# Wide attention by pairs of heads on the row halves, with value projections in three fp32r terms

## The chip, the cores and the metric

The kernel runs on the eight cores of one Trainium2 chip. Each core holds one sequence of 512 tokens with 128 features and runs eight stages one after another on it. The metric is the device time in microseconds (us) of the slowest core.

## What is computed

Only the third stage, the "wide" attention, changes. For a normalised input x (512 x 128) with 16 heads of width 64:

```python
def _L0_attn_b_ref(x, kernel, WO):
    q = jnp.einsum('bsm,hmd->bhsd', x, kernel[0])
    k = jnp.einsum('bsm,hmd->bhsd', x, kernel[1])
    v = jnp.einsum('bsm,hmd->bhsd', x, kernel[2])
    scale = jnp.float32(1.0 / (d * d * h))
    scores = jnp.einsum('bhsd,bhtd->bhst', q, k) * scale
    attn = jax.nn.softmax(scores, axis=-1)
    out = jnp.einsum('bhst,bhtd->bhsd', attn, v)
    out = jnp.transpose(out, (0, 2, 3, 1)).reshape(b, s, d * h)
    return jnp.einsum('bsf,fm->bsm', out, WO[0])
...
x = x + _L0_attn_b_ref(_layernorm(x, axis=-1), L0_attn_b_kernel, L0_attn_b_WO)
```

All is float32. The fast matmul type fp32r keeps only part of the mantissa, so where precision matters a number is split into a first part (rounded to fp32r) and a second part (the rest), and products are made in several terms.

## The kernel before

The program has one instruction stream for each engine; semaphores alone order them against each other. `wide_attention` (line 1372) works on 8 pairs of heads. Each engine runs through the same steps: step s holds the exponentials of pair s, the maxima of pair s+1, the value products and the sums of pair s-1, and the projections of q and k for pair s+2. Inside a step there are four places, u = 0 to 3.

- **Projections** (L1703): three fp32r matmuls of 128x512 for q and three for k of a pair. ScalarE copies the first part out of PSUM, one head at a time (L1524, 64 rows), and copies it a second time to other rows (L1530). VectorE subtracts to get the second part (L1607).
- **Maxima**: eight matmuls a step (L1715), each one query tile of one head against 512 keys over all 128 rows, the two parts of q stacked above each other. VectorE takes the row maximum of each (L1612, 128x512). TensorE transposes the eight columns of maxima (L1728), VectorE casts them (L1620, `maxT`) and a DMA of SyncE (L1504) puts them as an extra row of `q_am`.
- **Exponentials**: for each of eight (head, key tile) units two matmuls into one of two banks: L1743 over 128 rows and L1744 over 65 rows, the last of which subtracts the maximum. ScalarE does the exponential (L1545).
- **Value products** (L1758): float32 matmuls, two heads side by side on the column halves, at each u. The exponentials are also summed over the key tiles by GpSimd (L1492 to L1496), for the last head by VectorE.
- **Sums and division**: a matmul with ones (L1774) sums over the partitions; ScalarE copies the sums (L1550); four transposes turn them (L1783); VectorE takes the reciprocal of 8 numbers in each partition (L1624); 8 small matmuls spread them again (L1791); ScalarE copies the value product out (L1556) and VectorE multiplies (L1630).
- **Values** (L1691): one float32 matmul for each tile and half of the heads. **Output** (L1801): four matmuls for each pair, from step 6 on.

At the start of the stage GpSimd makes the norm's factor (L764), VectorE applies it (L769) and GpSimd sets constants (L1512, L1514). The order of the engines' work is written out by hand in the loops over `step` and `u`.

## Time and profile before

| | us |
|---|---|
| median of two runs | 494.93 (493.98 and 495.87) |
| the profiled execution | 493.97 |
| its span, first to last instruction (core 6) | 492.2 |
| spans of the eight cores | 484.9 to 492.2 |

The profile is of the slowest core. Its time is 1.8 us more than its span. Matmuls are pipelined: the next one starts before the one ahead has ended, so on TensorE start-to-start distances are read and not durations. DMA share and GB/s end a row of windows. PEclk is the granted TensorE clock, 1.00 for 2.4 GHz and 0.50 for 1.2 GHz. A row "x4" merges instructions that follow each other; a float32 matmul stands in it as two.

### The profile page before, as it was taken

How to read it: one execution, taken by the hardware profiler on the slowest of the kernel's cores; microseconds unless marked ns; L12 is line 12 of the kernel's file. 1: busy time of each engine (PE TensorE's matmuls, PEld its weight loads, DVE VectorE, ACT ScalarE, POOL GpSimd, SP SyncE). 2: the span in 40 equal slices, each digit the busy share in tenths (PEclk: the TensorE clock that was granted, in tenths of full speed). 3: DMA queues.
4: the chain of work that ended last, by engine and by line, in shares of the span. 5: the costliest groups of instructions: out<-in, count | busy, mean ns of one | idle time of the engine just before them, and what ended most of it. 6: DMA issues, size and time to landing. Idle time of an engine off the chain costs nothing.

```text
span 492.2 us, 6321 instructions; the slowest of 8 cores (484.9 to 492.2 us)
## 1 busy us (share of the span) xinstructions
PE 425.2 (86%) x2210; PEld 239.4 (49%) x2210; DVE 304.2 (62%) x716; ACT 264.7 (54%) x490; POOL 131.2 (27%) x104
## 2 busy tenths in 40 slices
PE   5788784986778999999997768999999869999984
PEld 2465542785444555556554227954433245443332
DVE  3551369975586666665223999448898044789803
ACT  2353259541667687665431756234877524477740
POOL 3710075313016564465421762010000021000001
PEclk8755597889799999999998968996699998559998
DMA  4410250000000000000002000000000000000000
GB/s 101 102 19 3 45 128 0 1 1 2 0 0 2 1 0 2 1 2 2 0 1 68 8 2 0 1 0 1 3 2 1 1 0 0 3 1 2 1 1 21
DMA packets 14430, 6.50 MB, mean 13 GB/s; under 512 B 9056, under 2 KB 13792, under 8 KB 14400
## 3 DMA queue, kind: packets, MB, share of 16 engines
q1 hardware_dynamic: 13728, 4.66, 4.1%
q0 software_dynamic: 672, 1.45, 1.3%
q8 instruction: 18, 0.29, 0.2%
q14 instruction: 12, 0.10, 0.1%
HBM read 5.71 MB, written 0.26 MB: 12 GB/s over the span
## 4 chain that ended last, share of the span: by engine, by line
PE 68%; DVE 21%; ACT 5%; issue 2%; POOL 2%; DMA 1%; DVEq 0%; ACTq 0%; POOLq 0%
PE banks L597 10%; PE banks L664 6%; PE banks L1758 6%; DVE ffn_gate L1080 4%; PE banks L545 3%; PE banks L1715 3%; PE banks L1743 3%; PE banks L1744 3%; DVE ffn_cand L1057 3%; PE banks L1169 3%; PE banks L1703 3%; PE banks L1175 2%; PE banks L673 2%; DVE ffn_top L1055 2%; PE banks L1801 2%
## 5 line engine op out<-in xcount | busy, mean ns | idle before, releaser
L464 DVE TENSOR_REDUCE attn_rowmax<-banks 128x1 f32<-128x512 f32 x128 | 81.3, 681 | 14.1 <-PE banks L597 13.7
L409 ACT ACTIVATE attn_probs<-banks 128x512 f32<-128x512 f32 x128 | 67.7, 602 | 23.9 <-PE banks L604 23.8
L764 POOL TENSOR_TENSOR norm_rstd<-norm_var_eps,power 128x4 f32<-128x4 f32 x8 | 9.1, 1141 | 230.8 <-DVE norm_var_eps L757 230.8
L1612 DVE TENSOR_REDUCE wide_rowmax<-banks 128x1 f32<-128x512 f32 x64 | 43.9, 691 | 32.1 <-PE banks L1715 31.5
L597 PE MATMUL banks<-attn_k_rows,attn_q_rows 64*128 64x512 f32 x128 | 62.4, 570 | 0.6 <-DVE attn_rowmax L464 0.4
L604 PE MATMUL banks<-attn_q_rows,attn_k_rows 64*128 64x512 f32 x128 | 58.8, 537 | 0.9 <-ACT attn_probs L409 0.9
L1545 ACT ACTIVATE wide_probs<-banks 128x512 f32<-128x512 f32 x64 | 36.8, 596 | 31.4 <-PE banks L1744 29.2
L597 PEld LDWEIGHTS banks<-attn_k_rows,attn_q_rows 64*128 64x128 f32 x128 | 26.2, 233 | 34.1 <-issue 22.6
L1492 POOL TENSOR_TENSOR wide_part_sums<-wide_probs 128x512 f32<-128x512 f32 x15 | 19.1, 1273 | 66.4 <-ACT wide_probs L1545 66.4
L1758 PE MATMUL banks<-wide_probs,wide_v 128*64 128x512 f32 x128 | 34.3, 616 | 0.0
L664 PE MATMUL banks<-attn_probs,spread_v_one 128*32 128x512 f32 x256 | 33.7, 616 | 0.0
L960 POOL TENSOR_TENSOR ffn_pair<-ffn_sim 128x2048 f32<-128x2048 f32 x8 | 30.1, 3777 | 4.7 <-ACT ffn_sim L991 4.7
L1169 PEld LDWEIGHTS banks<-ffn_diag,ffn_gate 128*128 128x128 f32 x256 | 29.7, 193 | 3.5 <-issue 2.0
L1169 PE MATMUL banks<-ffn_diag,ffn_gate 128*128 128x128 f32 x256 | 30.1, 276 | 1.1 <-DVE ffn_gate L1088 1.1
L1715 PE MATMUL banks<-wide_k_aa,wide_q_ab 128*128 128x512 f32 x64 | 27.0, 429 | 4.1 <-ACT wide_k_aa L1530 1.5
L1080 DVE SCALAR_TENSOR_TENSOR ffn_gate<-ffn_pair,ffn_best,ffn_gate 128x512 f32<-128x512 f32 x32 | 29.3, 971 | 0.0
L604 PEld LDWEIGHTS banks<-attn_q_rows,attn_k_rows 64*128 64x128 f32 x128 | 24.7, 216 | 8.4 <-issue 5.0
L1743 PE MATMUL banks<-wide_q_ab,wide_k_aa 128*128 128x512 f32 x64 | 26.4, 412 | 0.5 <-ACT wide_probs L1545 0.5
L1744 PE MATMUL banks<-wide_q_am,wide_k_b 65*128 65x512 f32 x64 | 25.3, 396 | 0.0
L1157 PE MATMUL banks<-ffn_xnT,ffn_w_wg 128*128 128x512 f32 x16 | 12.4, 866 | 15.0 <-DVE ffn_mlp_silu L1108 15.0
L732 PE MATMUL banks<-ident 128*128 128x512 f32 x30 | 18.6, 743 | 4.0 <-POOL ident L1882 1.5
L1016 ACT ACTIVATE ffn_gate<-ffn_pair,ffn_neg_best 128x512 f32<-128x512 f32 x32 | 20.4, 707 | 0.0
(251 smaller groups left out, 796.3 us busy)
## 6 DMA issues: line engine op xcount, KB each, us to landing
wide_w_q_whole<-in_L_attn_b_kernel_dram SPq DMA_DIRECT2D x1, 512.0 KB, 4.3
wide_w_k_whole<-in_L_attn_b_kernel_dram SPq DMA_DIRECT2D x1, 512.0 KB, 6.9
wide_w_wv<-in_L_attn_b_kernel_dram SPq DMA_DIRECT2D x1, 512.0 KB, 7.2
wide_w_wo<-in_L_attn_b_WO_dram SPq DMA_DIRECT2D x2, 256.0 KB, 7.0
lin_w_w<-in_L_ffn_W_dram SPq DMA_DIRECT2D x2, 256.0 KB, 3.8
attn_q_rows<-attn_maxT SPq DMA_DIRECT2D x32, 2.0 KB
x<-in_L_attn_a_x_dram SPq DMA_DIRECT2D x1, 256.0 KB, 3.6
ffn_w_wq<-in_L_ffn_Wq_dram SPq DMA_DIRECT2D x1, 256.0 KB, 4.5
```

The lines of the kernel that those rows point to most:

```text
L409: act.activation(probs[:, slot, first:first + SEQ], ps_exp[(UNITS * step + unit) % 3], ACT.Exp, scale=D ** -0.5).then_inc(exp_done, 1)
L464: dve.tensor_reduce(rowmax[:, step % 2, u:u + 1], bank, AX.X, ALU.max).then_inc(max_done, 1)
L597: return pe.matmul(bank, q[:, tile(unit)], k, start=True, stop=True)
L604: return pe.matmul(bank, k[:, tile(unit)], q, start=True, stop=True)
L664: last = pe.matmul(pv_banks[group][32 * j:32 * (j + 1), :], lhs, probs[:, slot, SEQ * kt:SEQ * (kt + 1)], start=(kt == 0), stop=(kt == TIL ...
L1080: dve.scalar_tensor_tensor(gate[:, b, h, :], pair[:, n, h].rearrange("p a k -> p (a k)"), best[:, n, h, TOP - 1:TOP], gate[:, b, h, :], AL ...
L1169: last = pe.matmul(ps_gate[b][:, P * c:P * (c + 1)], gate[:, b, h, P * c:P * (c + 1)], diag[:, b, h, :], start=(h == 0), stop=(h == PK_HEA ...
L1612: dve.tensor_reduce(rowmax[:, pair % 2, unit:unit + 1], ps_max[unit % 2], AX.X, ALU.max)\
L1715: pe.matmul(ps_max[unit % 2], q_ab[:, pair % SLOTS, h, tile(t)], k_aa[:, pair % SLOTS, h, :], start=True, stop=True).then_inc(max_full, 1)
L1743: pe.matmul(bank, k_aa[:, pair % SLOTS, h, keys], q_ab[:, pair % SLOTS, h, :], start=True, stop=False)
L1744: pe.matmul(bank, k_b1[:, pair % SLOTS, h, keys], q_am[:, pair % SLOTS, h, :], start=False, stop=True)\
L1758: last = pe.matmul(ps_pv[D * j:D * (j + 1), :], v[:, kt, D * head:D * (head + 1)], probs[:, pair % 2, j, SEQ * kt:SEQ * (kt + 1)], start=( ...
```

## The change

A pair of heads now lies on the 128 partitions, head 0 on rows 0 to 63 and head 1 on rows 64 to 127. Score matmuls use one row half each, in turn. The exponentials' scores are four terms (first x first, first x second, second x first, and minus the maximum, in which 64 rows hold one row that counts); the maxima's scores use only first x first. ScalarE no longer copies parts twice. A maximum is taken over both heads at once (128 x 2 x 512), from one pair of banks. The sums are divided where they stand, on all 128 partitions: a reciprocal of 256 columns, twice a step (128 columns, four times, for the last pair). The value weights are split too, and the value projection has three fp32r terms. GpSimd sets its constants after the normalisation and not during it.

```diff
-        self.wv = sb("wv", [P, HEADS, self.D], F32)
+        self.parts = {n: sb(f"{n}_parts", [P, 2, HEADS, self.D], F32R) for n in "qkv"}
...
+        ps_max = program.banks[:, 0:2 * SEQ]
+        ps_heads_max = [s.ps() for h in range(2)]
...
+            sp.wait_ge(minus_set, 3)
...
-            pool.wait_ge(norms.rstd_done, 1)
-            pool.memset(k_b1[D:D + 1, :, :, :].bitcast(F32), -1.0).then_inc(minus_set, 1)
+            pool.wait_ge(xn_done, TILES)
+            pool.memset(max_rows[:].bitcast(F32), 0.0).then_inc(minus_set, 1)
+            pool.memset(minus[:].bitcast(F32), 0.0).then_inc(minus_set, 1)
+            pool.memset(ones[:], 1.0).then_inc(ones_set, 1)
+            pool.wait_ge(w_a_done, 3)
+            pool.tensor_tensor(parts["v"][:, 1], weights.whole["v"][:], parts["v"][:, 0].bitcast(F32), ALU.subtract)\
+                .then_inc(w_v_done, 1)
...
-            def copy_first_part(n, pair, h):
-            def copy_sums(pair):
-            def copy_out(pair):
+                act.activation(part_a[n][:, pair % SLOTS, :], bank_of(n, pair), ACT.Copy).then_inc(a_done[n], 1)
...
+            def maxima(pair, t):
+                dve.wait_ge(max_full, TILES * pair + t + 1)
+                dve.tensor_reduce(rowmax[:, pair % 2, :, t], ps_max.rearrange("p (h k) -> p h k", h=2),
+                                  AX.X, ALU.max).then_inc(max_done, 1)
...
+            def invert_sums(pair, tiles):
+                bank = ps_last_sums if pair == LAST else ps_sums
+                columns = slice(P * tiles.start, P * tiles.stop)
+                dve.wait_ge(sums_full, pair + 1)
+                if pair:
+                    dve.wait_ge(normed_done, TILES * pair)
+                dve.reciprocal(rsum[:, columns], bank[:, columns]).then_inc(rsum_done, tiles.stop - tiles.start)
...
+            for step in range(PAIRS):
+                for u in range(TILES):
+                    if max_unit_at(step, u) is not None:
+                        maxima(*max_unit_at(step, u))
+                    if u < 2 and step + 2 < PAIRS:
+                        second_part("qk"[u], step + 2)
+                    if u == 2 and step + 1 < PAIRS:
+                        max_row(step + 1)
+                    if u in (1, 2) and step:
+                        invert_sums(step - 1, slice(2 * (u - 1), 2 * u))
+                    if u == 3 and step:
+                        normalise(step - 1, slice(0, TILES))
...
+                for xp, wp in ((0, 0), (1, 0), (0, 1)):
+                    if wp:
+                        pe.wait_ge(w_v_done, 1)
+                    last = pe.matmul(v_bank(n), xnT_part[:, xp, tile(kt)],
+                                     parts["v"][:, wp, heads, :].rearrange("p h d -> p (h d)"),
+                                     start=(xp + wp == 0), stop=(wp == 1))
...
+                for h in range(2):
+                    last = pe.matmul(ps_heads_max[h], part_a["q"][rows(h), pair % SLOTS, tile(t)],
+                                     part_a["k"][rows(h), pair % SLOTS, :], start=True, stop=True)
...
             def turn_maxima(pair):
-                pe.wait_ge(max_done, UNITS * (pair + 1))
+                pe.wait_ge(max_done, TILES * (pair + 1))
...
+            def scores_for_exp(pair, kt):
+                unit = 2 * (pair * TILES + kt)
+                if unit:
+                    pe.wait_ge(exp_done, unit)
+                for n, (k, q) in enumerate((("a", "a"), ("a", "b"), ("b", "a"), ("max", "max"))):
+                    for h in range(2):
+                        last = pe.matmul(ps_exp[h], left, right, start=(n == 0), stop=(n == 3))
...
-            def turn_sums(pair):
-            def spread_reciprocals(pair):
```

How the order moves, at two places. First TensorE, before, around the start of step 5: maxima's scores (L1715) and exponentials' scores (L1743, L1744) alternate, then the value product (L1758) of u = 0; ahead of them the spreading of the reciprocals (L1791) that ends step 4.

```order
L1783 MATMUL banks<-ident,wide_sumT 128x128 x4
...
L1791 MATMUL banks<-ident,wide_rsum 64x128 x8
L1715 MATMUL banks<-wide_k_aa,wide_q_ab 128x512
L1743 MATMUL banks<-wide_q_ab,wide_k_aa 128x512
L1744 MATMUL banks<-wide_q_am,wide_k_b 128x512
L1715 MATMUL banks<-wide_k_aa,wide_q_ab 128x512
...
L1758 MATMUL banks<-wide_probs,wide_v 64x512 x2
L1703 MATMUL banks<-wide_xnT_part,wide_w_q_parts 128x512 x3
```

The same engine now, u = 1 and 2 of such a step: scores of both heads (L1713, four terms of two, then L1689 for the maxima), value product (L1730), sums (L1744), projection of k (L1676), and the turn of the maxima (L1695).

```order
L1689 MATMUL banks<-wide_k_a,wide_q_a 128x512 x2
L1730 MATMUL banks<-wide_probs,wide_v 64x512 x2
L1744 MATMUL banks<-wide_part_sums,wide_ones 64x512 x2
L1676 MATMUL banks<-wide_xnT_part,wide_w_k_parts 128x512 x3
L1713 MATMUL banks<-wide_q_a,wide_k_a 128x512 x2
L1713 MATMUL banks<-wide_q_b,wide_k_a 128x512 x2
L1713 MATMUL banks<-wide_q_a,wide_k_b 128x512 x2
L1713 MATMUL banks<-wide_max_rows,wide_minus 128x512 x2
L1689 MATMUL banks<-wide_k_a,wide_q_a 128x512 x2
L1730 MATMUL banks<-wide_probs,wide_v 64x512 x2
L1695 MATMUL banks<-ident,wide_rowmax 8x128
```

The turning and the spreading of the sums are gone, and each `x2` is a pair on the two row halves (or, for L1730 and L1744, column halves).

Second, VectorE before, over the end of one step and the whole of the next one's maxima: reciprocal of 8 columns, second parts (L1607), the maxima (L1612).

```order
L1624 RECIPROCAL wide_rsum<-banks 128x8
L1607 TENSOR_TENSOR wide_k_b<-banks,wide_k_aa 64x512 x2
L1612 TENSOR_REDUCE wide_rowmax<-banks 128x1 x3
L1630 TENSOR_TENSOR wide_normed<-banks,wide_outT 128x512
L1612 TENSOR_REDUCE wide_rowmax<-banks 128x1 x5
L1607 TENSOR_TENSOR wide_q_ab<-banks,wide_q_ab 64x512
L1620 CAST wide_maxT<-banks 8x128
```

VectorE now, from u = 1 of a step to u = 3: the second part of k (L1571), half of the sums inverted (L1592), the last maximum of the next pair (L1576), the cast (L1584), the other half.

```order
L1571 TENSOR_TENSOR wide_k_b<-banks,wide_k_a 128x512
L1592 RECIPROCAL wide_rsum<-banks 128x256
L1576 TENSOR_REDUCE wide_rowmax<-banks 128x2
L1584 CAST wide_maxT<-banks 8x128
L1592 RECIPROCAL wide_rsum<-banks 128x256
L1576 TENSOR_REDUCE wide_rowmax<-banks 128x2
L1598 TENSOR_TENSOR wide_normed<-banks,wide_rsum 128x512
```

A reciprocal of 256 columns now stands between the second part of k and the last maximum of the next pair, and another one behind the cast.

## Rows read from the trace of the kernel before

**Rows 1.** The page's head, and each engine's busy time over 14 us of step 5.
```profile
span 492.2 us, 6321 instructions; the slowest of 8 cores (484.9 to 492.2 us)
...
211.00:225.00 14.00, 14.00 (x73) 7.88 (x71) 9.24 (x15) 10.19 (x19) 7.68 (x7) 1.00 0.00 0
```
**Rows 2.** Timeline of TensorE in step 5: start us, duration us.
```profile
211.04 0.50 PE L1715 MATMUL banks<-wide_k_aa,wide_q_ab 128*128 128x512 f32 x1
211.38 0.39 PE L1743 MATMUL banks<-wide_q_ab,wide_k_aa 128*128 128x512 f32 x1
...
212.87 1.08 PE L1758 MATMUL banks<-wide_probs,wide_v 128*64 128x512 f32 x4
213.88 0.98 PE L1703 MATMUL banks<-wide_xnT_part,wide_w_q_parts 128*128 128x512 f32 x3
214.70 0.40 PE L1715 MATMUL banks<-wide_k_aa,wide_q_ab 128*128 128x512 f32 x1
...
222.63 0.60 PE L1783 MATMUL banks<-ident,wide_sumT 128*128 128x128 f32 x4
...
224.07 1.04 PE L1791 MATMUL banks<-ident,wide_rsum 128*64 128x128 f32 x16
225.05 0.50 PE L1715 MATMUL banks<-wide_k_aa,wide_q_ab 128*128 128x512 f32 x1
```
**Rows 3.** Timeline of TensorE in the sixth stage, narrow attention on row halves.
```profile
361.42 0.49 PE L597 MATMUL banks<-attn_k_rows,attn_q_rows 64*128 64x512 f32 x1
361.43 0.49 PE L604 MATMUL banks<-attn_q_rows,attn_k_rows 64*128 64x512 f32 x1
361.76 0.39 PE L597 MATMUL banks<-attn_k_rows,attn_q_rows 64*128 64x512 f32 x1
```
**Rows 4.** Groups of VectorE, shapes apart: count, busy us, mean ns, idle before.
```profile
L1612 DVE TENSOR_REDUCE wide_rowmax<-banks 128x1 f32<-128x512 f32 x64 | 43.9, 691 | 32.1 <-PE banks L1715 31.5
L1607 DVE TENSOR_TENSOR wide_q_ab<-banks,wide_q_ab 64x512 fp32r<-64x512 f32 x16 | 11.0, 690 | 2.8 <-ACT wide_q_ab L1524 2.4
L1620 DVE CAST wide_maxT<-banks 8x128 fp32r<-8x128 f32 x8 | 2.2, 278 | 2.8 <-PE banks L1728 2.7
L477 DVE RECIPROCAL attn_rsum<-banks 128x16 f32<-128x16 f32 x8 | 2.0, 246 | 23.3 <-PE banks L673 23.3
L1624 DVE RECIPROCAL wide_rsum<-banks 128x8 f32<-128x8 f32 x8 | 1.7, 208 | 18.9 <-PE banks L1783 18.9
L1072 DVE RECIPROCAL ffn_zinv<-ffn_zsum 128x4 f32<-128x4 f32 x8 | 1.4, 178 | 0.3
```
**Rows 5.** A group of ScalarE from the page: count, busy us, mean ns, idle before.
```profile
L1545 ACT ACTIVATE wide_probs<-banks 128x512 f32<-128x512 f32 x64 | 36.8, 596 | 31.4 <-PE banks L1744 29.2
```
**Rows 6.** A small DMA: count, KB, us from issue to landing.
```profile
attn_w_bv<-in_L_attn_b_b_qkv_dram SPq DMA_DIRECT2D x1, 0.5 KB, 2.2
```
**Rows 7.** The normalised tiles of the wide stage: min/median/max ns, first and last start.
```profile
L769 DVE TENSOR_SCALAR wide_xn<-x,norm_mean_var,norm_rstd x4: 328/1452/2759, 120.1 to 123.1; 128x128 f32<-128x128 f32 x4
```
**Rows 8.** Timeline of the wide stage's start: start us, duration us.
```profile
120.16 2.65 POOL L1512 MEMSET wide_k_b<- 1x3072 f32 x1
...
125.26 1.65 PE L1703 MATMUL banks<-wide_xnT_part,wide_w_q_parts 128*128 128x512 f32 x3 [1.41 <-DVE wide_xnT_part L1641]
...
137.34 0.27 PE L1728 MATMUL banks<-ident,wide_rowmax 128*8 128x128 f32 x1 [0.79 <-DVE wide_rowmax L1612]
...
141.88 0.46 PE L1743 MATMUL banks<-wide_q_ab,wide_k_aa 128*128 128x512 f32 x1
```
**Rows 9.** Timeline of VectorE at the wide stage's end.
```profile
263.06 0.75 DVE L1675 TENSOR_TENSOR x<-x,banks 128x256 f32<-128x256 f32 x2 [1.32 <-PE banks L1801]
```
**Rows 10.** Windows of two us: PE, PEld, DVE, ACT, POOL busy (count), PEclk.
```profile
128.00:130.00 2.00, 2.00 (x4) 0.73 (x3) 0.26 (x1) 1.72 (x4) 0.00 (x0) 0.50 0.00 0
...
438.00:440.00 2.00, 2.00 (x11) 0.78 (x13) 2.00 (x5) 1.56 (x4) 0.00 (x0) 0.50 0.00 1
442.00:444.00 2.00, 2.00 (x17) 0.61 (x13) 1.85 (x4) 1.81 (x4) 0.00 (x0) 1.00 0.00 0
```

More of the change, by code:

```diff
@@ new lines, in _ @@
+            max_row(0)
+            second_part("q", 1)
+            second_part("k", 1)
+            maxima(1, 0)
+            for step in range(PAIRS):
+                for u in range(TILES):
+                    if max_unit_at(step, u) is not None:
+                        maxima(*max_unit_at(step, u))
+                    if u < 2 and step + 2 < PAIRS:
+                        second_part("qk"[u], step + 2)
[5 more added lines that the diff above has]
+                        normalise(step - 1, slice(0, TILES))
@@ L1679, in _ @@
+            for t in range(TILES):
+                invert_sums(LAST, slice(t, t + 1))
+                normalise(LAST, slice(t, t + 1))
+                if t == 2:
+                    add_out(0)
+            add_out(1)
         @s.tensor
@@ L1761, in weigh_values @@
+                for h in range(2):
+                    head = 2 * pair + h
+                    last = pe.matmul(pv_bank(pair)[rows(h), :], v[:, kt, D * head:D * (head + 1)],
+                                     probs[:, pair % 2, h, kt, :], start=(kt == 0), stop=(kt == TILES - 1))
                 if kt == TILES - 1:
@@ L1766, in add_sums @@
                 pe.wait_ge(ones_set, 1)
[L1767 to L1774 removed]
+                pe.wait_ge(part_done, 2 * (pair + 1))
+                if pair:
+                    pe.wait_ge(rsum_done, TILES * pair)
+                else:
+                    pe.wait_ge(v_done, 3)
@@ L1775, in add_sums @@
+                for h in range(2):
+                    last = pe.matmul(ps_sums[rows(h), :], ones[:], part_sums[:, pair % 2, h, :],
                                      start=True, stop=True)
                 last.then_inc(sums_full, 1)
-            def turn_sums(pair):
-                pe.wait_ge(sumT_done, pair + 1)
-                if pair + 2 < PAIRS:
-                    pe.wait_ge(maxT_done, pair + 3)
-                for t in range(TILES):
-                    last = pe.transpose(ps_misc[:, tile(t)], sumT[:, tile(t)], ident[:])
-                last.then_inc(sums_turned, 1)
@@ new lines, in project_out @@
+            def project_out(pair, tiles):
+                if pair == 0:
+                    pe.wait_ge(b_done["q"], PAIRS)
+                    pe.wait_ge(b_done["k"], PAIRS)
+                    pe.wait_ge(v_done, 2 * FIRST_V)
+                for t in tiles:
+                    pe.wait_ge(normed_done, TILES * pair + (t + 1 if pair == LAST else TILES))
+                    last = pe.matmul(ps_y[t // 2][:, tile(t % 2)], normed[:, pair, tile(t)], wo[:, pair, :],
+                                     start=(pair == 0 and t % 2 == 0),
+                                     stop=(pair == LAST and t % 2 == 1))
+                    if pair == LAST:
+                        last.then_inc(y_full, 1)
@@ L1815, in _ @@
             projection("k", 0)
[L1816 to L1843 removed]
+            scores_for_max(0, 0)
@@ new lines, in _ @@
+            projection("q", 1)
+            scores_for_max(0, 1)
+            projection("k", 1)
+            scores_for_max(0, 2)
+            pe.wait_ge(w_a_done, 3)
+            values(0)
+            scores_for_max(0, 3)
+            values(1)
+            turn_maxima(0)
+            scores_for_max(1, 0)
+            pe.wait_ge(minus_set, 4)
+            for step in range(PAIRS):
+                for u in range(TILES):
+                    scores_for_exp(step, u)
+                    if max_unit_at(step, u) is not None:
+                        scores_for_max(*max_unit_at(step, u))
+                    if step:
+                        weigh_values(step - 1, u)
+                    if u == 2 and step + 1 < PAIRS:
+                        turn_maxima(step + 1)
+                    if step == LAST and u:
+                        weigh_values(LAST, u - 1)
+                    if u == 1 and step:
@@ L1864 @@
+                    if step == PAIRS - 2:
+                        project_out(u, range(TILES))
+                    if step == LAST and u < 2:
+                        project_out(4 + u, range(TILES))
+            add_last_sums(2)
+            weigh_values(LAST, 3)
+            project_out(PAIRS - 2, range(TILES))
+            project_out(LAST, range(TILES))
 class Start:
```

430 lines of the change are left out of this document (151 added, 279 removed).

## The prediction

> **What bounds the kernel now.** I read the page's head for the span (492.2 us), then the windows over the wide stage, the timeline of TensorE inside one step, and last the groups of VectorE. The reader is to see in the windows that in step 5 TensorE is busy for all of 14.00 us at full clock while VectorE has 9.24 and ScalarE 10.19 [rows 1]: TensorE sets the time of the steps. The stage's exponentials begin at 141.88, step 5 runs from 211.04 to 225.05, and the stage ends at 263.06 + 0.75 = 263.81 [rows 2, 8, 9]. So steps 0 to 4 take 69.5 us (211.38 less 141.88, both the first exponentials' matmul), step 5 takes 14.0, and the rest 38.4 (263.81 less 225.39, the same place 0.34 after 225.05). Ahead of step 0 TensorE waits for VectorE and ScalarE most of the time.
>
> **TensorE's work in a step after the change.** Seven score matmuls and the way into the value product take 212.87 - 211.04 = 1.83 us: the first 0.34, six more 0.25 each with the way out in it [rows 2]. Matmuls on opposite row halves do run together: L597 and L604 start at 361.42 and 361.43, the next pair 0.34 later [rows 3]. So one u has five pairs for 0.34 + 4 x 0.25 = 1.34 us (four for the exponentials, one for the maxima). The sixteen exponentials' matmuls of before become sixteen pairs, no gain; eight maxima's matmuls become four pairs, which saves 1.0. A value product stays 1.0 us (212.87 to 213.88), a projection 0.8 (213.88 to 214.70) [rows 2]. The four turns of the sums (0.5, their row without its drain) and their spreading (225.05 - 224.07 = 1.0) go. The values stay near 0.8 in three terms against two float32 passes twice as long each. By work alone a step falls by 2.5 us to 11.5, and by about 12.3 with values. ScalarE loses its copies; it has one exponential pair, 2 x 0.60 [rows 5], for each u, hidden beside the value product.
>
> **What is late next.** VectorE. A maximum now reads 1,024 columns: 0.69 for 512, and (0.691 - 0.278) / 384 = 1.08 ns for each further column give 0.69 + 0.55 = 1.24 [rows 4]. The reciprocal grows from 8 columns to 256. From 8 to 16 columns it costs (246 - 208) / 8 = 4.8 ns a column, from 4 to 8 (208 - 178) / 4 = 7.5, though the row of 4 reads another memory. Other operations cost 1.08. So R, a reciprocal of 256, lies between 0.208 + 248 x 0.00108 = 0.48 and 0.208 + 248 x 0.0075 = 2.07; by 4.8 it is 1.40. I take 1.5, near the two rows that read PSUM as this does.
>
> VectorE's queue is strict, and in u = 1 and 2 it holds: second part of k, R, the last maximum, the cast. TensorE's turn of the maxima (L1695) waits for that maximum. From the step's start TensorE ends u = 0 at 1.34 + 1.0 + 0.8 = 3.15 and u = 1 (with sums, at most 1.0) at 3.15 + 4.15 = 7.3. Then: 0.15 until the last projection matmul has drained (0.39 long, 0.25 apart), copy on ScalarE 0.6, second part 0.69, R = 1.5, maximum 1.24, some 0.2 for the handovers: 4.4. The turn comes at 11.7; TensorE is there at 7.3 + 1.34 + 1.0 = 9.65 and stands for 2.0 us. Behind the turn wait, on TensorE, everything of u = 3; and VectorE's cast, SyncE's DMA and with it the next step's exponentials. After the turn come 0.1, 1.34, 1.0 and 0.8 for values: a step of 14.95 us. Step 5 has no values, but there the DMA decides: turn 0.27, cast 0.28, and 2.2 for a small transfer [rows 4, 6, 8] come to 2.8 with handovers, so 14.5. This is where the saving of TensorE's work goes.
>
> **The terms.**
> - The stage's start. The four normalising operations have a median of 1.45 us and a minimum of 0.33 [rows 7], while GpSimd clears `wide_k_b` for 2.65 [rows 8]; now GpSimd waits for them. That frees 2 us. GpSimd's three memsets (1,216 columns) then fall beside the subtraction of k's weights, which delays the next operation by something between 0 and 1.3; I count a gain of 1.5. From the first projection (125.26) to the first exponentials' matmul it took 16.6 us. Now: two projections at 1.2 GHz and a copy 3.65, pair 0.8, maximum 1.24 and second part of k 0.7 to 6.4; three more maxima, each in a loop with one matmul pair, 1.24 + 0.6, to 11.9; turn, cast and DMA 2.8: 14.7. Gain 1.9, with the above 3.4.
> - Step 0 has no value products; each u is the loop exponentials' pairs, drain, 2 x 0.6 on ScalarE, 2.4 us, and the turn of pair 1 waits for second part and maximum without R. 11.4 in all. Steps 1 to 4: 4 x 14.95 = 59.8. Together 71.2 against 69.5: +1.7.
> - Step 5: 14.5 against 14.0: +0.5.
> - Step 6, the tail: step 6 has no projections, so the stall is only 0.4 and most of TensorE's saving stays: -1.7. In step 7 a matmul saving of 1.5 stands against the end: four times (reciprocal of 128 columns, 0.208 + 120 x 0.0052 = 0.83, multiplication 0.28 as for the cast's 128 columns, and handovers) 4.8 us in a row on VectorE where a turn, a reciprocal of 8 and a spreading stood. I count 0.
>
> Sum: -3.4 + 1.7 + 0.5 - 1.7 = -2.9 us. The profiled span of 492.2 becomes 489.3, its time of 493.97 becomes 491.1; the median shown is 1.0 above that execution, so I forecast 492.0 from 494.93. The stages behind the wide one move earlier as they are.
>
> The page "VectorE: DVE Perf Modes" of the Trainium skill (First, the fixed hardware budget) says that Reciprocal is an iterated divide "with a repeat count of 8". Eight cycles of its 0.96 GHz clock would be an estimated 8.3 ns a column and R = 2.3; the rows' 4.8 to 7.5 bear out that it iterates, and not the eight. The first rival below goes by the rows' upper end.
>
> The page "TensorEngine Tiling (Array Packing)" (Key Properties) says that changing the tiling mode drains TensorE. The trace agrees with a way in of 0.1 to 0.15 us (1.01 for four passes) [rows 2]; the new step changes mode 12 times and not 8, an estimated 0.4 to 0.6 us, which would matter only if TensorE bound the step.
>
> **Rivals.**
> - *Dear reciprocal (slower).* R = 2.07 or a little more, the slope of the 4 and 8 column rows. Each of steps 1 to 5 grows by 0.6 to 0.8, and the second reciprocal of the step then pushes the multiplication (L1598) behind the start of the next value product, 0.3 more; the tail by 4 x 0.35. Together +6.5: 498.5. It is slower than before from R = 1.9 on. For it: the steeper slope, and attn's 16 columns scatter. Against: the two PSUM rows.
> - *Cheap reciprocal, TensorE nearly binds.* R = 0.48: the turn is free at 10.7, each of steps 1 to 5 loses 1.0, step 6 0.4, the tail 4 x 0.45: -7.2, so 484.8. For it: long operations may amortise what small ones show. Against: both slopes.
> - *The clock.* In a stretch of TensorE busy with row-half pairs alone the granted clock was 0.50 (438 to 440); two us after full-height value products came in it was 1.00 (442 to 444) [rows 10]. The stage's start is at 0.50 too (128 to 130). After the change the start and step 0 hold pairs and projections but no value product. If the clock stays low until step 1, step 0 grows by about 4 (a u of 3.7 for 2.4) and the start by 1: 497.0. For it: that stretch. Against: three projections and values in full height in between.
> - *The change doesn't do what it says* (the halves don't overlap with four terms in the same two banks): 20 matmuls more a step, 20 x 0.25 = 5 us less the stall of 2.0, over 8 steps +24: 516. Rows 3 speak against it.
>
> **How the numbers follow.** Forecast case 0.56; dear reciprocal 0.14; cheap 0.15; clock 0.12; no overlap 0.03. The range takes in the cheap and the dear one and the clock: 484 to 501. Own range of the forecast case: 488 to 496. A measurement of this kernel tells about 2% (9.9 us) from no change. Below 485.0 lies most of the cheap case: 0.13. Above 504.8 the no-overlap case and a part in which dear reciprocal and low clock meet: 0.07. Within: 0.80.
>
> **What would show it.** The profile after should have: L1592 of 256 columns near 1.5 us; L1576 near 1.24; TensorE idle about 2 us ahead of each L1695 released by L1576, in steps 1 to 5; pairs of L1713 starting together, 0.25 apart; normalising operations of 0.33 and the first L1713 near 138.3; PEclk 1.00 from step 1 on. Wrong would be: no idle time before L1695 (cheap reciprocal), a step over 15.5 us, L1713 pairs 0.5 apart, or PEclk of 0.50 beyond the first 14 us.

## The result, and the profile after

The changed kernel takes 502.4 us (median of 11 runs, 500.2 to 510.8) where the one before took 494.3 beside it. In some executions of both kernels, and in nearly all of the experiments below, some of the cores run throttled for long; without those executions the medians are 501.3 and 494.1, and the ratio is 1.014, 95% interval 1.011 to 1.017. I had predicted 492.0, with a range of 484 to 501. It is slower by more than it was to be faster, and just outside the range; the difference is under 2%, but its interval lies wholly above 1.

The head of the page after, of core 4 (the other seven cores span 494.2 to 498.3 us):

```profile
span 498.9 us, 6189 instructions; the slowest of 8 cores (494.2 to 498.9 us)
```

The steps first. TensorE of core 4 from the middle of step 1 to the start of step 2 (start us, duration us, idle time before and what ended it); it answers to [rows 2]:

```profile
155.37 1.08 PE L1730 MATMUL banks<-wide_probs,wide_v 128*64 128x512 f32 x4
158.24 0.27 PE L1695 MATMUL banks<-ident,wide_rowmax 128*8 128x128 f32 x1 [1.79 <-DVE wide_rowmax L1576]
158.44 0.69 PE L1713 MATMUL banks<-wide_q_a,wide_k_a 64*128 64x512 f32 x2
158.93 0.63 PE L1713 MATMUL banks<-wide_q_b,wide_k_a 64*128 64x512 f32 x2
159.36 0.63 PE L1713 MATMUL banks<-wide_q_a,wide_k_b 64*128 64x512 f32 x2
159.78 0.63 PE L1713 MATMUL banks<-wide_max_rows,wide_minus 64*128 64x512 f32 x2
160.21 0.63 PE L1689 MATMUL banks<-wide_k_a,wide_q_a 64*128 64x512 f32 x2
160.77 1.67 PE L1730 MATMUL banks<-wide_probs,wide_v 128*64 128x512 f32 x4
162.36 0.98 PE L1661 MATMUL banks<-wide_w_v_parts,wide_xnT_part 128*128 128x512 f32 x3
163.27 0.51 PE L1713 MATMUL banks<-wide_q_a,wide_k_a 64*128 64x512 f32 x2
```

The step began at 146.64 (its first L1713). The turn of the maxima (L1695) starts at 158.24, 11.6 us into it, behind 1.79 us of idle time that L1576 ends. That is the predicted stall. What comes behind it isn't: the pairs of L1713 stand 0.42 apart and not 0.24, and from turn to next step it takes 5.0 us where 3.25 was expected. The windows of core 4 say why (length, busy us of PE, PEld, DVE, ACT, POOL, then PEclk):

```profile
147.00:158.00 11.00, 9.44 (x52) 4.16 (x48) 6.40 (x6) 4.60 (x9) 6.21 (x6) 1.00 0.01 1
158.00:160.00 2.00, 1.76 (x9) 1.35 (x11) 1.63 (x3) 0.00 (x0) 0.40 (x1) 0.65 0.00 0
160.00:162.00 2.00, 2.00 (x8) 0.41 (x6) 1.61 (x2) 1.09 (x2) 0.88 (x1) 0.50 0.01 2
162.00:164.00 2.00, 2.00 (x11) 1.14 (x11) 0.80 (x2) 0.60 (x1) 1.63 (x2) 1.00 0.00 0
```

Behind the stall the granted clock falls to 0.50, its lower level of 1.2 GHz. It is back at 1.00 when the step ends, and the mean over the whole step (146.64 to 163.27) is 0.90, so a long window hides most of it. Steps 1 to 4 of core 4 take 16.63 to 16.71 us, step 5, where the clock stays up, 14.28. All cores show it: the stall is 1.79 or 1.80 us in each of the 40 steps 1 to 5, and in 32 of them the clock falls behind it. In the other eight, one on each core, it doesn't: seven of those are steps of 1 to 4, and take 15.1 us.

VectorE of core 4 in step 2, with the queue of the prediction (second part of k, reciprocal, last maximum, cast, second reciprocal); it answers to [rows 4]:

```profile
171.39 0.69 DVE L1571 TENSOR_TENSOR wide_k_b<-banks,wide_k_a 128x512 fp32r<-128x512 f32 x1 [2.16 <-ACT wide_k_a L1531]
172.00 1.75 DVE L1592 RECIPROCAL wide_rsum<-banks 128x256 f32<-128x256 f32 x1
173.66 1.16 DVE L1576 TENSOR_REDUCE wide_rowmax<-banks 128x2 f32<-128x1024 f32 x1
175.19 0.28 DVE L1584 CAST wide_maxT<-banks 8x128 fp32r<-8x128 f32 x1 [0.37 <-PE banks L1695]
175.40 1.74 DVE L1592 RECIPROCAL wide_rsum<-banks 128x256 f32<-128x256 f32 x1
```

Two things are to be seen: the reciprocal takes 1.74 us, and ahead of the second part of k VectorE waits 2.16 us for ScalarE with nothing to do, although the sums that the reciprocal needs are there (TensorE has ended them by 169.8).

The start of the stage, core 4, first VectorE and TensorE around the normalisation, then the first exponentials' matmul; it answers to [rows 7, 8]:

```profile
115.98 1.12 DVE L769 TENSOR_SCALAR wide_xn<-x,norm_mean_var,norm_rstd 128x128 f32<-128x128 f32 x4 [0.91 <-POOL norm_rstd L764]
...
118.89 1.65 PE L1676 MATMUL banks<-wide_xnT_part,wide_w_q_parts 128*128 128x512 f32 x3 [1.41 <-DVE wide_xnT_part L1617]
...
134.17 0.79 PE L1713 MATMUL banks<-wide_q_a,wide_k_a 64*128 64x512 f32 x2 [0.83 <-DMA wide_max_rows<-wide_maxT]
```

From the first normalising operation to the first exponentials' matmul: 18.2 us, against 21.75 before (core 6, [rows 8] and the first start of [rows 7]). The start gained what it was to gain.

The end of the stage, VectorE of core 4; it answers to [rows 9]. `L1592` and `L1598` alternate four times, the first and the last pair are shown:

```profile
259.26 0.96 DVE L1592 RECIPROCAL wide_rsum<-banks 128x128 f32<-128x128 f32 x1 [2.69 <-PE banks L1757]
260.32 0.29 DVE L1598 TENSOR_TENSOR wide_normed<-banks,wide_rsum 128x128 f32<-128x128 f32 x1
...
263.38 0.95 DVE L1592 RECIPROCAL wide_rsum<-banks 128x128 f32<-128x128 f32 x1
264.43 0.29 DVE L1598 TENSOR_TENSOR wide_normed<-banks,wide_rsum 128x128 f32<-128x128 f32 x1
265.68 0.42 DVE L1604 TENSOR_TENSOR x<-x,banks 128x256 f32<-128x256 f32 x1 [0.96 <-PE banks L1768]
```

The measure for what follows is the **length of the wide stage**, from the first normalising operation to the end of the last addition into x. It is 143.1 to 143.8 us on the eight cores before and, after, 150.1 on core 4 and 149.2 to 149.3 on the others. So some 6 of the 7 us (501.3 less 494.1) are in this stage. A further 0.1 to 0.8, core by core, stands just behind it: to the transposes of the next stage (L1142) it is 153.8 us on core 4 and 152.5 to 153.0 on the others after, and 146.0 to 147.3 before.

The experiments ran on four chips, and their numbers are taken from the cores with a mean granted clock of 0.84 or more: the stage's length in the profiled execution, and the median span of these cores over all executions. A span is that of one core, so it isn't to be held against the kernel's time, which is that of the slowest. Core 4 of the changed kernel (0.833) falls under this bar, as other cores whose clock fell often do, but with these cores of the same executions counted the changed kernel's median is 495.9 too.

| kernel | stall before the turn, steps 1 to 4 | a step of 1 to 4 | wide stage | median span (cores) |
|---|---|---|---|---|
| before | none | 14.8 to 14.9, step 4 14.0 | 143.1 to 143.8 | 489.6 (191) |
| changed | 1.80 | 16.6, or 15.1 | 149.2 to 149.3 | 495.9 (80) |
| e1, stall filled | filled | 15.1 | 143.4 to 143.9 | 490.1 (16) |
| e2, reciprocals and sums early | 1.83 | 16.7, or 15.1 | 149.7 to 150.6 | 496.4 (13) |
| e3, a copy for the reciprocal | 0.51 | 13.8 | 134.8 to 135.1 | 480.1 (22) |
| e4, constants beside normalisation | 1.80 | 16.6, or 15.1 | 149.1 to 150.6 | 496.1 (17) |
| e5, swap | 0.33 | 13.63 | 135.7 to 136.7 | 482.6 (24) |
| e6, swap and one subtraction | 0.93 | 14.22 | 138.7, 138.8 | 485.4 (4) |
| e10, swap and two subtractions | 1.53 | 14.82, once 16.26 | 140.1 to 142.9 | 489.6 (6) |
| e7, values in float32 | 1.80 | 16.8 | 147.8, 152.1 | 497.5 (14) |
| e8, swap, filled start | 0.33 | 13.63 | 133.4 to 133.7 | 478.9 (30) |
| e9, swap, start filled further | 0.33 | 13.63 | 131.4 to 131.8 | 478.9 (40) |
| e11, filled start, no swap | 1.80 | 16.6, or 15.1 to 15.2 | 144.8 to 145.0 | 490.8 (24) |
| e12, e9 with the end filled | no such core profiled | | | 477.4 (19) |

### The profile page after: what moved, and what is told of

The parts are those of the page before. It is cut to its first block, busy times and chain, and to the rows that moved or that the text cites. A ratio compares the mean times of both kernels' runs of the same rounds, so it can differ in the third digit from the quotient of the medians.

```text
span 498.9 us, 6189 instructions; the slowest of 8 cores (494.2 to 498.9 us)
## 1 busy us (share of the span) xinstructions
PE 427.3 (86%) x2194; PEld 231.1 (46%) x2194; DVE 309.6 (62%) x678; ACT 228.4 (46%) x426; POOL 129.8 (26%) x107
## 4 chain that ended last, share of the span: by engine, by line
PE 66%; DVE 20%; ACT 5%; issue 4%; DMA 2%; POOL 1%; DVEq 0%; ACTq 0%; SPq 0%; POOLq 0%
PE banks L597 10%; PE banks L1713 7%; PE banks L664 6%; PE banks L1730 6%; DVE ffn_gate L1080 4%; PE banks L1676 3%; PE banks L545 3%; DVE ffn_cand L1057 3%; PE banks L1169 3%; PE banks L732 2%; PE banks L1661 2%; PE banks L1175 2%; PE banks L673 2%; PE banks L1689 2%; PE banks L640 2%
## 5 line engine op out<-in xcount | busy, mean ns | idle before, releaser
L597 PE MATMUL banks<-attn_k_rows,attn_q_rows 64*128 64x512 f32 x128 | 60.9, 559 | 0.8 <-DVE attn_rowmax L464 0.8
L1544 ACT ACTIVATE wide_probs<-banks 128x512 f32<-128x512 f32 x64 | 34.7, 595 | 51.3 <-PE banks L1713 51.3
L1576 DVE TENSOR_REDUCE wide_rowmax<-banks 128x2 f32<-128x1024 f32 x32 | 38.7, 1208 | 20.2 <-PE banks L1689 19.9
L1520 POOL TENSOR_TENSOR wide_part_sums<-wide_part_sums,wide_probs 128x512 f32<-128x512 f32 x28 | 35.0, 1273 | 23.2 <-ACT wide_probs L1544 23.2
L1730 PE MATMUL banks<-wide_probs,wide_v 128*64 128x512 f32 x128 | 37.1, 668 | 0.0
L1592 DVE RECIPROCAL wide_rsum<-banks 128x256 f32<-128x256 f32 (+1 forms) x18 | 28.1, 1564 | 10.9 <-PE banks L1744 8.2
L1517 POOL TENSOR_TENSOR wide_part_sums<-wide_probs 128x512 f32<-128x512 f32 x16 | 20.1, 1277 | 45.5 <-ACT wide_probs L1544 45.5
L732 PE MATMUL banks<-ident 128*128 128x512 f32 x30 | 21.5, 847 | 3.7 <-POOL ident L1845 1.5
L1157 PE MATMUL banks<-ffn_xnT,ffn_w_wg 128*128 128x512 f32 x16 | 10.6, 751 | 13.9 <-DVE ffn_mlp_silu L1108 13.9
L1022 ACT ACTIVATE ffn_diag<-ident,ffn_zinv 128x128 f32<-128x128 f32 x32 | 10.2, 390 | 18.2 <-DVE ffn_zinv L1072 18.2
```

Source lines behind the costliest of these rows:

```text
L597: return pe.matmul(bank, q[:, tile(unit)], k, start=True, stop=True)
L1520: last = pool.tensor_tensor(part, part, p[:, kt, :], ALU.add)
L1544: act.activation(probs[:, pair % 2, h, kt, :], ps_exp[h], ACT.Exp, scale=SCALE).then_inc(exp_done, 1)
L1576: dve.tensor_reduce(rowmax[:, pair % 2, :, t], ps_max.rearrange("p (h k) -> p h k", h=2), AX.X, ALU.max).then_inc(max_done, 1)
L1730: last = pe.matmul(pv_bank(pair)[rows(h), :], v[:, kt, D * head:D * (head + 1)], probs[:, pair % 2, h, kt, :], start=(kt == 0), stop=(kt = ...
```

## The experiments

### What the stall costs: e1, e3

```diff
 # e1, TensorE, step loop
+if u == 2 and 1 <= step and step + 2 < PAIRS:
+    pe.wait_ge(b_done["k"], step + 3)
+    keep_clock_up(pe, ps_proj["k"], ident, 2)
 if u == 2 and step + 1 < PAIRS:
     turn_maxima(step + 1)
 # e3, VectorE
-dve.reciprocal(rsum[:, columns], bank[:, columns])
+dve.tensor_copy(rsum[:, columns], bank[:, columns])
```

> In steps 1 to 5 TensorE waits for the second part of k and then multiplies two 128x512 float32 matmuls (0.4 to 0.5 us each at the full clock) into the bank that this part has left, in the very place where it otherwise idles some 1.8 us before the turn of the maxima. The turn itself comes no earlier. Theory A (the stall lets the granted clock fall to 0.50 for the exponentials' matmuls behind it, and that fall costs about 1.7 us in each of steps 1 to 4): the clock stays at 1.00 behind the turn, the pairs of L1713 stay about 0.24 us apart, steps 1 to 4 come down from 16.6 to about 15.0 us, and the kernel takes 495 to 496.5 us, 6 to 7 below the changed kernel and level with the one before. Theory B (the steps are long because VectorE's queue or the row-half matmuls themselves are slow, and the clock only reflects little work): no change, 502 us, or a little more for the added work.

> A copy stands in place of the reciprocal of the 256 columns: this kernel leaves out the division by the sums, and nothing else. Theory A (the reciprocal's 1.74 us is what delays the turn): the copy takes 0.35 to 0.6 us, the turn comes 1.1 to 1.4 us earlier, the stall is 0.4 to 0.8 us, the clock stays at 1.00 behind it, steps 1 to 4 take 13.7 to 14.4 us and the kernel 486 to 491 us. Theory B (the clock falls for want of work in the row-half matmuls, whatever the stall): the clock still falls to 0.50 in steps 1 to 4 and the kernel stays over 497 us. The tail gains some 2.5 us as well, since there four reciprocals of 128 columns (0.95 us each) stand one behind the other.

e1, core 4, the same place in step 1 as above. The products L732 now stand where TensorE idled; the turn comes no earlier (158.56), but what is behind it runs at full clock:

```profile
156.69 1.98 PE L732 MATMUL banks<-ident 128*128 128x512 f32 x4
158.56 0.27 PE L1695 MATMUL banks<-ident,wide_rowmax 128*8 128x128 f32 x1
158.77 0.50 PE L1713 MATMUL banks<-wide_q_a,wide_k_a 64*128 64x512 f32 x2
159.10 0.39 PE L1713 MATMUL banks<-wide_q_b,wide_k_a 64*128 64x512 f32 x2
```

The steps take 15.05 to 15.10 us, the stage 5.3 to 5.8 us less than in the changed kernel, and the median span is 5.8 lower (I had put 6 to 7 on the kernel's time). The product itself had taken twice the time that I had assumed (0.98, not 0.4 to 0.5), which filled the gap just so. Useless work in an idle place thus takes back nearly the whole loss: theory A holds, theory B falls. In e3 the copy takes 0.41, the stall is 0.51 and the clock stays up: 13.8 a step, as expected. With the tail's share it takes 14 us off the stage, and the median span is 15.8 below the changed kernel's, inside the 11 to 16 that I had expected (486 to 491 for 502.4).

### Which order of VectorE's queue: e2, e5

```diff
 # e2, VectorE, u = 0 and 1; the sums (TensorE) in u = 0
 second_part("q", step + 2)
+invert_sums(step - 1, slice(0, 2))
 ...
+invert_sums(step - 1, slice(2, 4))
 second_part("k", step + 2)
 # e5, VectorE, u = 1; the second half stays in u = 2
+invert_sums(step - 1, slice(0, 2))
 second_part("k", step + 2)
-invert_sums(step - 1, slice(0, 2))
```

> The matmuls of the sums move one quarter of a step earlier, and the first half of the reciprocals goes ahead of the second part of k on VectorE, the second half ahead of k too, so that between the last maxima of k and the turn of the maxima no reciprocal of 1.74 us stands. Theory A (VectorE's queue sets the turn): TensorE's idle time before the turn falls from 1.8 us to 0.3 to 0.9, the clock stays at 1.00, steps 1 to 4 take 13.5 to 14.3 us, and the kernel 486 to 492 us, below both. If only the stall goes and the clock still falls to 0.50 (theory B), steps take about 15 and the kernel 496 to 498. If the second part of k, now later by two reciprocals, sets the turn in its place (theory C), the stall stays at 1.5 or more and the time at 500 to 503.

> The first half of the reciprocals goes ahead of the second part of k on VectorE, into the 2.1 us in which VectorE waits for ScalarE's copy of k; the matmuls of the sums stay where they are. By the profile of the changed kernel the sums are there at 169.8, the reciprocal then ends at 171.5, where the copy of k has just landed (171.4), so the last maximum comes some 1.6 us earlier. Theory A (that order of VectorE's queue makes the stall, and the stall makes the clock fall): TensorE idles 0.3 to 0.6 us before the turn, the clock stays at 1.00, steps 1 to 4 take 13.5 to 13.9 us for 16.6 and 15.1, and the kernel 486 to 490 us, some 12 to 15 below the changed one and 1 to 1.7% below the one before. Theory B (the clock falls because of the row-half matmuls themselves): idle 0.3 to 0.6, but steps still lose 1.5 to the clock, 15.0 to 15.4 each, and the kernel takes 494 to 497.

e2 changed nothing: the stall is 1.83 and the median span 496.4. VectorE of e2, core 4, in one step:

```profile
170.10 0.69 DVE L1571 TENSOR_TENSOR wide_q_b<-banks,wide_q_a 128x512 fp32r<-128x512 f32 x1 [2.15 <-ACT wide_q_a L1531]
170.70 1.75 DVE L1592 RECIPROCAL wide_rsum<-banks 128x256 f32<-128x256 f32 x1
172.37 1.16 DVE L1576 TENSOR_REDUCE wide_rowmax<-banks 128x2 f32<-128x1024 f32 x1
173.45 1.74 DVE L1592 RECIPROCAL wide_rsum<-banks 128x256 f32<-128x256 f32 x1
175.10 0.63 DVE L1571 TENSOR_TENSOR wide_k_b<-banks,wide_k_a 128x512 fp32r<-128x512 f32 x1
```

Both reciprocals still stand behind the wait for ScalarE's copy of q (2.15 us of nothing) and now ahead of the second part of k. Theory C: two reciprocals ahead of it do what one behind it did. An order is earlier only if it falls into idle time. e5 does that, and its VectorE, core 4, reads:

```profile
167.23 1.76 DVE L1592 RECIPROCAL wide_rsum<-banks 128x256 f32<-128x256 f32 x1 [0.70 <-PE banks L1748]
168.91 0.63 DVE L1571 TENSOR_TENSOR wide_k_b<-banks,wide_k_a 128x512 fp32r<-128x512 f32 x1
169.45 1.21 DVE L1576 TENSOR_REDUCE wide_rowmax<-banks 128x2 f32<-128x1024 f32 x1
```

and its TensorE, at the turn of the same step:

```profile
170.72 0.27 PE L1699 MATMUL banks<-ident,wide_rowmax 128*8 128x128 f32 x1 [0.32 <-DVE wide_rowmax L1576]
```

13.63 us a step, clock 1.00 throughout, the stage 12.5 to 13.5 us shorter than in the changed kernel and the median span 7.0 below the kernel before. Its two fastest executions took 486.0 and 487.0, and the kernel before took 497.0 in its fastest on that chip. This is theory A, and the changed kernel's design is the faster one, by one swapped line.

### How long a stall: e6, e10

```diff
 # VectorE, step loop of e5, ahead of the last maximum (e6: once, steps 1 to 5; e10: twice, steps 1 to 4)
+dve.tensor_tensor(spare[:, step, :], bank_of("k", step + 2),
+                  part_a["k"][:, (step + 2) % SLOTS, :].bitcast(F32), ALU.subtract)
 maxima(*max_unit_at(step, u))
```

> The order of the swap, and one more subtraction of 512 columns (0.69 us, into a spare tile, used by nothing) ahead of the last maximum in steps 1 to 5, so that the stall before the turn is 1.0 to 1.3 us and not 0.3 to 0.6. It places the point between a stall that costs itself alone and one that brings the clock down. If a stall of this length leaves the clock at 1.00, the steps take 14.2 to 14.5 us; if it brings it down as that of 1.8 us does, 15.7 to 16.2.

> The order of the swap with two more subtractions ahead of the last maximum in steps 1 to 4 (nothing uses them): the stall before the turn is 1.5 to 1.6 us in place of 0.33 (swap) and 0.93 (one subtraction), which both left the clock at 1.00. In the changed kernel, at 1.8 us, it fell in most steps. If a stall of this length brings the clock down, steps take 16.3 to 16.6 us; if not, 14.8 to 15.0. Either way the row-half matmuls and everything else in the step are the same as in the swap, so that only the length of the stall differs.

Each added 0.6 us of stall cost its 0.6 us and no more: 13.63, 14.22, 14.82. The clock stayed at 1.00 in all ten such steps of the two cores of e6 in the table, and in 31 of the 32 of the eight cores of e10. The exception, core 4 of e10, its turn and windows:

```profile
188.12 0.27 PE L1704 MATMUL banks<-ident,wide_rowmax 128*8 128x128 f32 x1 [1.54 <-DVE wide_rowmax L1577]
...
188.00:190.00 2.00, 1.88 (x13) 1.14 (x15) 1.63 (x3) 0.45 (x1) 0.55 (x1) 0.97 0.01 2
190.00:192.00 2.00, 2.00 (x5) 0.50 (x2) 1.84 (x3) 0.64 (x2) 1.77 (x2) 0.50 0.00 0
192.00:194.00 2.00, 2.00 (x11) 1.18 (x11) 0.30 (x1) 0.60 (x1) 0.73 (x1) 0.68 0.00 0
```

So the row-half matmuls, the same in all these kernels, don't bring the clock down in these steps. The wait does, as it grows: never at 0.33, 0.51 and 0.93 us, once in 32 at 1.53, in 32 of 40 at 1.80. A step in which it falls is 1.5 us longer.

That is shown for these steps, in which float32 value products and full-height projections stand between the pairs. In the narrow attention of the kernel before, core 6, PEclk falls to 0.50 in the window 414 to 416 and stays there to 440, and TensorE is busy for 1.94 of 2.00 us or more in every window of two us from 410 on, for the most part with matmuls of 32 and 64 rows:

```profile
414.00:416.00 2.00, 2.00 (x6) 0.93 (x4) 0.58 (x1) 2.00 (x4) 0.00 (x0) 0.57 0.00 0
```

No wait stands there, so for stretches of such matmuls alone the kind of matmul isn't ruled out.

### Other parts of the change: e4, e7

```diff
 # e4, GpSimd
-pool.wait_ge(xn_done, TILES)
+pool.wait_ge(norms.rstd_done, 1)
 pool.memset(max_rows[:].bitcast(F32), 0.0)
 # e7, TensorE, values: one matmul for three
+pe.matmul(v_bank(n), xnT_part[:, 0, tile(kt)].bitcast(F32), weights.whole["v"][:, heads, :]...,
+          start=True, stop=True)
```

> GpSimd's memsets stand beside the normalisation again, as in the kernel before; nothing else is changed back. Theory A (the memset of 2.6 us and VectorE's passes over 512 columns slow one another down, and the start gained part of its 3.6 us by their parting): the four normalisations of the wide attention take longer than 0.34 us each, together 0.5 to 2.0 us more, and the kernel 502.9 to 504.4 us. Theory B (the start's gain comes from the form of the normalisation and of the projections alone): no change, 502.4, since with four short passes the memset, now 0.95 us, lies beside only part of them.

> The changed kernel with the value projections made as in the kernel before, in one float32 matmul of 512 columns (two passes) instead of three fp32r ones; its inputs are the rounded first parts, so the low part of the normalised inputs is left out. Theory A (the three terms are neutral in time): float32 takes 0.98 us where the three take 0.90 to 0.96, four such matmuls stand in steps 1 to 4 and two in step 0, so 0 to 0.5 us in all, within 0.2% of the changed kernel. Theory B (float32 passes at full height count more for the clock than fp32r ones, so the fall behind the stall, or the low clock of the start, is shorter): 3 us or more below the changed kernel.

The normalisation beside the memset, to be held against its 1.12 us above: first the kernel before, then e4, both core 4.

```profile
116.41 3.33 DVE L769 TENSOR_SCALAR wide_xn<-x,norm_mean_var,norm_rstd 128x128 f32<-128x128 f32 x4 [0.91 <-POOL norm_rstd L764]
...
115.69 1.63 DVE L769 TENSOR_SCALAR wide_xn<-x,norm_mean_var,norm_rstd 128x128 f32<-128x128 f32 x4 [0.91 <-POOL norm_rstd L764]
115.72 0.95 POOL L1498 MEMSET wide_max_rows<- 128x1024 f32 x1
```

In e4 it is theory A in its lower part: 0.5 us more, and 0.66 to the first projection (3.57 against 2.91). In the median span it isn't to be seen (496.1 against 495.9). Most of what the start gained here (5.34 to 2.91 us on core 4) comes with the memset's being shorter (0.95 for 2.65), not from its place: beside the two the normalisation takes 1.63 and 3.33.

e7 is undecided. Its steps with a fallen clock are 0.17 longer, 0.7 in steps 1 to 4 where I had put 0 to 0.5 in all, and the clock fell behind the stall in all five steps of both cores of the table. On core 4 the clock stayed at 1.00 in the start until 126, which no run explains, and the stage took 147.8, on core 5 152.1. The median span is 1.6 above the changed kernel's, so the 3 us below it that theory B asked for aren't there. The three terms are not where the loss lies.

### The start and the end: e8, e9, e11, e12

```diff
 # e8: e5, and
-keep_clock_up(pe, ps_pv, ident, 2)      # ahead of the transposes
+keep_clock_up(pe, ps_pv, ident, 3)
 ...
+keep_clock_up(pe, ps_pv, ident, 1)      # behind the transposes; behind projection("k", 0); ahead of step 0
 # e9: e8, and half products ahead of scores_for_max(0, 3), of turn_maxima(0) and behind it;
 #     the product ahead of step 0 no longer waits for the second part of k
+pe.matmul(bank[:, 0:2 * P], ident[:], ident[:].unsqueeze(1).to_broadcast([P, 2, P]), start=True, stop=True)
 # e11: the start of e9 on the changed kernel. e12: e9, and half, half and one product between the last output tiles
```

> The swap, and four float32 products of the identity (0.98 us each at full clock) in places of the stage's start where TensorE waits for VectorE, ScalarE or the DMA: one more before the transposes, one behind them, one behind the first two projections, one before step 0. Theory A (the start's clock of 0.50, from 118 to 138 us, comes from the idle time of 1.65 and 1.41 us around the transposes, like the fall behind the turn): the clock stays at 1.00 through the start, the first L1713 comes 1.5 to 4 us earlier after the first normalising operation than the 18.2 of the changed kernel, step 0 takes 11.0 to 11.6 us instead of 12.2 to 12.5, and the kernel 482 to 486 us, 2.5 to 5 below the swap alone. Theory B (row-half pairs and thin work let the clock fall there whatever stands in the gaps, or VectorE's maxima bound the start): no more than 1 us below the swap.

> The swap with the filled start, and more filling: half products (256 columns, 0.49 us) in the gaps of 0.43 us before the fourth maxima matmul, before the turn and behind it, so that the clock may also survive the thin stretch of 128 to 132 us, behind which it had still fallen to 0.50 for the first exponentials of step 0. Theory A (any thin stretch lets the clock fall, full-height products in it prevent that): the first pairs of L1713 in step 0 start 0.24 us apart and not 0.43, step 0 takes 11.0 to 11.4 us instead of 12.0, and the undisturbed cores take 477 to 478.5 us, 0.5 to 1.5 below the filled start before it. Theory B (the fillers delay the chain of maxima by as much as they give back): 478 to 480, no gain.

> The filled start alone, with VectorE's order as in the changed kernel (no swap). Theory A (start and steps lose to the clock each for themselves, in their own gaps): from the first normalising operation to the first L1713 15.0 us and step 0 10.8, as with swap and filled start, some 4.7 us less than the changed kernel in all; the stall of 1.8 us in steps 1 to 5 is still there, and the clock still falls in four of these five, 16.6 us a step. The undisturbed cores take 489 to 493 us. Theory B (once the clock is up at the start it stays up through the steps, since what counts is how it came in): steps of 15.1 in most, and 484 to 486.

> The swap with the filled start, and the three gaps of 0.55, 0.77 and 1.10 us between the last output projections filled too (half, half and one product). Before it the clock had fallen there: the two products of the identity that follow (L732) took 3.6 us for 1.96, and the transposes of the next stage stand behind them. Theory A (the clock stays up, the transposes start when the normalisation is ready): L732 1.96 us and 0.3 to 1.2 us less in all, 476.5 to 478.5 on undisturbed cores. Theory B (the normalisation decides when the transposes start, as the products were no later than it): 0 to 0.3 less. Against the kernel before it should be 2.5 to 3.5% faster.

In the changed kernel (core 4) the clock is 0.50 from 118 to 138 us; gaps of 1.65 and 1.41 us stand around the transposes (116.38), and it stays low although TensorE is busy without a pause from 124 to 132, of which this is one window:

```profile
128.00:130.00 2.00, 2.00 (x5) 1.03 (x5) 1.23 (x1) 0.40 (x1) 0.00 (x0) 0.50 0.00 0
```

In e8 (core 0) it is 1.00 until 130 and 0.50 from 132 to 134, where the first exponentials' matmuls stand. With the thin stretch filled too, the windows of e9, core 4, are at 1.00 all through, and the first pairs of step 0 stand 0.23 to 0.31 apart:

```profile
126.00:128.00 2.00, 2.00 (x9) 1.22 (x8) 1.40 (x2) 0.60 (x1) 0.00 (x0) 1.00 0.00 0
128.00:130.00 2.00, 1.97 (x9) 0.91 (x8) 1.63 (x4) 0.60 (x1) 0.00 (x0) 1.00 0.00 0
130.00:132.00 2.00, 1.93 (x10) 1.05 (x10) 1.79 (x3) 0.00 (x0) 0.00 (x0) 1.00 0.01 2
...
131.23 0.49 PE L1722 MATMUL banks<-wide_q_a,wide_k_a 64*128 64x512 f32 x2
131.54 0.42 PE L1722 MATMUL banks<-wide_q_b,wide_k_a 64*128 64x512 f32 x2
```

From the first normalising operation (116.21) that is 15.0 us for 18.2, and step 0 takes 10.8 for 12.2 to 12.5. The stage shrinks by 4.4 us on top of the swap (135.9 to 131.5 on core 4), and by 4.4 without it (149.2 to 144.8, e11), where the clock goes on falling in the steps: theory A of e11, each gap for itself. Between e8 and e9 the stage shows 2 us, more than the 0.5 to 1.5 of theory A, while the median spans are equal, as theory B had it; they come from two chips, and that small a gain isn't resolved in the span. e12 keeps the clock up behind the stage: L732 takes 1.95 us and not the 3.62 of e9 or the 3.75 of the changed kernel, from the last output tile to the transposes it is 3.9 us (core 6, 262.06 to 265.97) for 4.6 in e9 (core 4, 246.68 to 251.29), and the median span is 1.5 lower. In the profiled execution of e12 all cores have a mean clock under 0.80, but around its transposes PEclk is 1.00 (250 to 270). The transposes of the changed kernel (core 4), first, and of e12 (core 6):

```profile
266.25 3.75 PE L732 MATMUL banks<-ident 128*128 128x512 f32 x4 [0.67 <-DVE x L1604]
269.79 1.06 PE L1142 MATMUL banks<-ident,ffn_xn 128*128 128x128 f32 x4
```

```profile
263.23 1.95 PE L732 MATMUL banks<-ident 128*128 128x512 f32 x4 [0.67 <-DVE x L1609]
265.97 1.01 PE L1147 MATMUL banks<-ident,ffn_xn 128*128 128x128 f32 x4 [0.79 <-DVE ffn_xn L774]
```

e12's median span of 477.4 is 2.5% below the kernel before and 3.7% below the changed one. The three fastest executions of e9 took 484.1 to 485.1 us where the kernel before took 497.9 in its fastest on that chip.

## Why the prediction was wrong, step by step

- **TensorE's work and VectorE's queue.** Right along the path through the step. The pairs run together, 0.23 to 0.24 apart; a maximum takes 1.21 (predicted 1.24); the turn comes 11.6 us into the step (11.7), behind a stall of 1.8 (2.0), released by L1576. Where the clock holds, a step takes 15.1 (14.95). What was too small is the step "by work alone", 12.3 with values: in e5, with a wait of 0.33, a step takes 13.63, so the work is 13.3. The path had 12.95 (14.95 less 2.0), and the sum goes by the path.
- **"TensorE is there at 9.65 and stands for 2.0 us"**, and then "0.1, 1.34, 1.0 and 0.8 for values". This is the step that failed: I let the stall cost itself alone, and took the 3.25 us behind it at full clock. The clock fell to 0.50 there, and the 3.25 became 5.0 (3.5 where the clock held). Steps 1 to 4 took 66.6 us for 59.8 on core 4; on the others one of the four kept its clock and step 5 lost its own. Filled (e1), this alone gives back 5.3 to 5.8 us of the stage, nearly the distance to the kernel before.
- **The clock rival** had the right thing in the wrong place. I asked of the kind of matmul (row halves), from [rows 10], and priced the clock in the start and step 0 alone; the wait ahead of them was what to ask of. Its part in step 0 was real as well, though smaller than priced: step 0 took 12.5 for 11.4, where I had put about 4 on it.
- **The start:** -3.6 us for -3.4 (core 4 after against core 6 before; against core 4 before it is -3.2). Right in size by luck: up to the first projection it is 2.2 for 1.5, behind it 1.3 for 1.9, and the two misses cancel. I put the memset's share down to its place, and most of it comes with its being shorter.
- **Step 5:** 14.28 for 14.5 on core 4, 15.4 to 15.8 on the cores on which the clock fell in it.
- **The rest:** +0.2 for -1.7. Step 6 gave 1.0, not 1.7. The end costs 1.1: the chain from the first reciprocal of 128 columns to the last multiplication takes 5.46 (259.26 to 264.72) for 4.8, since each reciprocal takes 0.95 for 0.83 and an addition of 0.41 stands among them.
- **The reciprocal:** 1.74 us for 256 columns, 0.95 for 128, 6.2 ns a column between them, inside the bounds of 0.48 and 2.07 and above the 1.5 taken. The estimate by "VectorE: DVE Perf Modes" of the Trainium skill, 2.3, was too high, my own too low. The dear rival didn't come about: the 0.24 by which the reciprocal of 1.74 is longer than mine adds at most as much to a step.

The sum for core 4, against core 6 before: start -3.6; steps 0 to 4 +9.6 (79.1 us for 69.5: the predicted +1.7, 1.1 more in step 0, 6.8 more in steps 1 to 4); step 5 +0.3; the rest +0.2. That is +6.5, and the stage's lengths differ by 6.4 (150.1 less 143.7).

The page "TensorE: Matmul & The Clock Gate" of the Trainium skill (HAM oscillation) describes a matmul kernel whose every group starts on a throttled clock, as TensorE waits ahead of it for a DMA. The runs here show the same form, with a wait of 1.80 us for VectorE in place of the DMA and a PEclk of 0.50 behind it.

## What to carry to other kernels

A wait of TensorE, where it bounds the kernel, can have two prices: its length, and the matmuls behind it at half clock; read PEclk in windows of two us right behind each predicted wait, and price the second where a wait elsewhere in the trace shows it. In the kernel before, core 6, it stood at the start of the stage: TensorE waited 4.06 us ahead of the transposes and 1.41 behind them, and PEclk was 0.53 from 124 to 126. That 1.80 us can be enough only the changed kernel showed. A faster stage that makes TensorE wait can so become a slower one, and useless work in the gap tells within one run which of the two prices is paid. When an operation is moved ahead in a strict queue, move it into idle time: ahead of an instruction that waits for something else, not behind it.
